# Edge rounds of a third of a batch, a fifth kv buffer, and q spread by one fp32 product

## The edit

The loop goes by rounds of one third. In round n TensorE spreads q for third n+1, VectorE forms the logits of third n, weighs third n-7 and adds third n-8; the steps between logits and weights of a batch are dealt out over fixed rounds. The kv ring has five buffers, and a batch's sums are stored five batches behind its load. q stays in fp32 and is spread by one fp32 product a slot, so the one-hot matrix is fp32 too, and the splitting of q into three pieces is gone from the set-up and the node phase. In layer 0 the running sums lie in a tile that is not in use yet.

```diff
-PIECES = 3
+PIECES = 1
...
-        q_sb = hold("q_sb", [P, PIECES, NT, HC], BF16)
+        q_sb = hold("q_sb", [P, PIECES, NT, HC])
...
-        def split_q(pool, first_taken, split, q_of, rest):
...
-        KV = 4
+        KV = 5
...
+        TO_WEIGH, TO_ADD = 7, 8
+        STORE_LAG = 5
...
-                to_edge = sb("to_edge", [P, 2, MOST, P], BF16)
+                to_edge = sb("to_edge", [P, 2, MOST, P])
...
+                rounds = range(NSUB * begin, NSUB * end + TO_ADD)
+                def behind(n, lag):
+                    return divmod(n - lag, NSUB) if NSUB * begin <= n - lag < NSUB * end else None
+                def ongoing(b):
+                    return begin <= b < end
...
-                    for b in range(begin, end + 3):
+                    for b in range(begin, end + STORE_LAG):
                         if b < end:
                             load(b)
-                        if b - 3 >= begin:
-                            store(b - 3)
+                        if b - STORE_LAG >= begin:
+                            store(b - STORE_LAG)
...
# TensorE
+                    spread_q(begin, 0)
+                    for n in rounds:
+                        i, third = divmod(n, NSUB)
+                        if third == 0 and ongoing(i - 1):
                             turn_logits(i - 1)
+                        if behind(n, -1):
+                            spread_q(*behind(n, -1))
+                        if third == 1 and ongoing(i - 1):
                             spread_ends(i - 1)
+                        if third == 1 and ongoing(i - 2) and i - 2 > begin:
+                            spread_factor(i - 2)
+                        if third == 2 and ongoing(i - 1):
                             spread_change(i - 1)
                             turn_ex(i - 1)
+                        if behind(n, TO_WEIGH):
+                            sum_slots(*behind(n, TO_WEIGH))
...
# VectorE
+                    make_to_edge(begin, 0)
+                    for n in rounds:
+                        i, third = divmod(n, NSUB)
+                        if behind(n, -1):
+                            make_to_edge(*behind(n, -1))
+                        if third == 0 and ongoing(i - 2):
+                            limits(i - 2)
+                        if third == 1 and ongoing(i - 2):
+                            factors(i - 2)
+                        if third == 1 and ongoing(i - 1):
                             segments(i - 1)
+                        if third == 2 and ongoing(i - 1):
                             maxima(i - 1)
+                        if behind(n, TO_WEIGH):
+                            make_to_node(*behind(n, TO_WEIGH))
+                            weigh(*behind(n, TO_WEIGH))
+                        if behind(n, 0):
+                            logits(*behind(n, 0))
+                        if behind(n, TO_ADD):
+                            b, j = behind(n, TO_ADD)
+                            if j == 0 and b > begin:
+                                rescale(b)
+                            add(b, j)
...
# ScalarE
+                    for n in rounds:
+                        i, third = divmod(n, NSUB)
+                        if behind(n, TO_WEIGH):
+                            put_weights(*behind(n, TO_WEIGH))
+                        if third == 0 and ongoing(i - 2):
+                            growth(i - 2)
+                        if third == 2 and ongoing(i - 1):
                             exponentials(i - 1)
                             take_ex(i - 1)
```

More of the change, by code:

```diff
@@ L173, in setup_phase @@
                 empty = sb("empty", [P, OUT])
-                q_rest = sb("q_rest", [P, 2, GROUP, HC])
                 slot_i = sb("slot_i", [P, SLOT_GROUPS], I32)
@@ L234, in setup_phase @@
                 product, projected, q_taken, stored = (sem(n) for n in ("product", "projected", "q_taken", "stored"))
-                q_split, emptied, empty_out, ended = (sem(n) for n in ("q_split", "emptied", "empty_out", "ended"))
+                emptied, empty_out, ended = (sem(n) for n in ("emptied", "empty_out", "ended"))
                 floats, rel_turned, rel_taken, src_turned, src_taken = (sem(n) for n in (
@@ L304, in _ @@
                     pool.wait_ge(slots_in, 16 * SLOT_GROUPS)
-                    split_q(pool, q_taken, q_split, lambda g: proj[:, ts(g, GROUP), Q0:K0], q_rest)
                 QUAD = 4
@@ L602, in edge_phase @@
                 carry = sb("carry", [P, OUT])
-                run = sb("run", [P, 2, BATCH, OUT])
+                if layer == 0:
+                    run = skip[:, :, :].rearrange("p i c -> p (i c)")[:, 0:2 * BATCH * OUT].rearrange("p (u s c) -> p u s c", u=2, c=OUT)
+                else:
+                    run = sb("run", [P, 2, BATCH, OUT])
                 wv = sb("wv", [P, 2, MOST, HEADS, CH + 1])
@@ L668, in _, with spread_q @@
                     regs = [pe.alloc_register(f"q_at_{layer}_{s}") for s in range(BATCH)]
-                    def spread_q(b, j, at):
+                    at = []
+                    def spread_q(b, j):
                         n = NSUB * b + j
+                        if j == 0:
+                            pe.reg_load(regs, q_at[0:1, slots_of(b)])
+                            at[:] = [pe.snap(r, min_val=0, max_val=(NT - 1) * HC) for r in regs]
                         pe.wait_ge(to_edge_made, n + 1)
@@ L720, in sum_slots @@
                         ins.then_inc(summed, 1)
[L722 to L727, removed]
-                            turn_logits(i - 1)
[L729 to L735, removed]
+                    spread_q(begin, 0)
+                    for n in rounds:
+                        i, third = divmod(n, NSUB)
+                        if third == 0 and ongoing(i - 1):
+                            turn_logits(i - 1)
+                        if behind(n, -1):
+                            spread_q(*behind(n, -1))
+                        if third == 1 and ongoing(i - 1):
                             spread_ends(i - 1)
-                        if new:
-                            spread_q(i, 1, at)
-                        if mid:
+                        if third == 1 and ongoing(i - 2) and i - 2 > begin:
+                            spread_factor(i - 2)
+                        if third == 2 and ongoing(i - 1):
                             spread_change(i - 1)
                             turn_ex(i - 1)
[L742 to L747, removed]
+                        if behind(n, TO_WEIGH):
+                            sum_slots(*behind(n, TO_WEIGH))
                 @block.vector
@@ L856, in add @@
                             ins.then_inc(added, 1)
[L858 to L865, removed]
-                            segments(i - 1)
[L867 to L871, removed]
-                            maxima(i - 1)
[L873 to L901, removed]
@@ new lines, in _ @@
+                    make_to_edge(begin, 0)
[8 more added lines that the diff above has]
+                        if third == 1 and ongoing(i - 1):
+                            segments(i - 1)
+                        if third == 2 and ongoing(i - 1):
+                            maxima(i - 1)
+                        if behind(n, TO_WEIGH):
[8 more added lines that the diff above has]
+                            add(b, j)
+                        if splits and third == 2 and i < n_parts:
+                            dve.wait_ge(w_topped, i + 1)
+                            if i >= 1:
+                                dve.wait_ge(w_out, 32 * i)
@@ L928, in _ @@
                         act.dma_start(w_raw[:, :], d["expert_w"][0]).then_inc(w_in, 16)
[L929 to L934, removed]
+                    for n in rounds:
[5 more added lines that the diff above has]
+                        if third == 2 and ongoing(i - 1):
                             exponentials(i - 1)
                             take_ex(i - 1)
[L937 to L940, removed]
+                        if splits and third == 0 and 1 <= i <= n_parts:
                             act.wait_ge(w_rested, i)
@@ L943, in _ @@
                             act.dma_start(w_lo_t[i - 1], w_rest[:, :].bitcast(F32)).then_inc(w_out, 16)
-                        if splits and i < n_parts:
-                            if i >= 1:
+                            if i < n_parts:
                                 act.dma_start(w_raw[:, :], d["expert_w"][i]).then_inc(w_in, 16)
+                        if splits and third == 1 and i < n_parts:
                             act.wait_ge(w_in, 16 * (i + 1))
@@ L969, in node_phase @@
                 kv_rows = sb("kv_rows", [P, 3, G, 2 * HC])
-                q_full = sb("q_full", [P, 3, G, HC])
-                q_rest = sb("q_rest", [P, 2, G, HC])
                 psT = [pb(f"psT{i}") for i in range(2)]
@@ L975, in node_phase @@
                     "w_in", "ones", "comb", "combined", "node_turned", "hT_ready", "product", "kv_taken", "rest_taken"))
```

(10 more changed lines are left out.)

## The computation

```python
q = (x @ Wq.T + bq).reshape(N, H, C)   # k, v alike
logits = (q[dst] * k[src]).sum(-1) * (1.0 / np.sqrt(C))
m = jax.ops.segment_max(logits, dst, num_segments=N)
e = jnp.exp(logits - m[dst])
denom = jax.ops.segment_sum(e, dst, num_segments=N)
alpha = e / (denom[dst] + 1e-16)
msg = v[src] * alpha[..., None]
out = jax.ops.segment_sum(msg, dst, num_segments=N).reshape(N, HC)
...
h = relu(conv(layernorm(x), 1)); h = relu(conv(h, 2))
x = x + sigmoid(h @ Wo.T + bo)
x = x + experts(layernorm(x))
```

## Baseline

| what | value |
|---|---|
| time, median of 3 (range) | 4364.72 us (4359.27 to 4379.72) |
| profiled execution: own time, span | 4350.83 us, 4348.8 us |
| TensorE busy, share of span | 2633.7 us, 61% |
| TensorE weight loads busy | 2321.0 us, 53% |
| VectorE busy | 2206.3 us, 51% |
| ScalarE busy | 796.0 us, 18% |
| GpSimd busy | 1892.7 us, 44% |
| stretch 1800 to 2400 us (second edge phase) | TensorE 300.85, VectorE 290.75, GpSimd 357.37 us; granted clock 0.50 |
| stretch 1550 to 1650 us (end of the first edge phase) | TensorE 58.01, VectorE 67.17, GpSimd 2.28 us; granted clock 0.50 |

### Profiler output for the unedited kernel

One profiled execution on the slowest core, in us unless ns is written; L12 is line 12 of the kernel. 1 busy time (PEld: TensorE's weight loads), 2 busy tenths in 40 slices (PEclk: granted clock), 3 DMA queues, 4 the chain that ended last, 5 costly groups with the idle time before them and its releaser, 6 DMA issues. The chain is left out here.

```text
span 4348.8 us, 53970 instructions
## 1 busy us (share of the span) xinstructions
PE 2633.7 (61%) x15561; PEld 2321.0 (53%) x15561; DVE 2206.3 (51%) x5968; ACT 796.0 (18%) x1665; POOL 1892.7 (44%) x1832
## 2 busy tenths in 40 slices
PE   5145555555555465155545554454562999999999
PEld 4034444454444454144444444444452888898898
DVE  6145656564454463145454445444563555555555
ACT  0000000000000002000000000000000666666665
POOL 2646667675666513666655666565530000000000
PEclk8555555555555555555555555555555999999999
DMA  5234444443333323133333433333335000000000
GB/s 172 67 77 113 111 117 115 113 115 83 82 78 79 78 58 81 48 80 79 79 77 79 84 82 78 77 79 78 78 68 161 9 18 18 10 9 18 18 10 9
DMA packets 370325, 313.79 MB, mean 72 GB/s; under 512 B 277755, under 2 KB 311443, under 8 KB 370048
## 3 DMA queue, kind: packets, MB, share of 16 engines
q1 hardware_dynamic: 289264, 159.56, 17.1%
q0 software_dynamic: 58432, 122.90, 10.8%
q10 hardware_dynamic: 22352, 27.74, 2.5%
HBM read 222.38 MB, written 87.67 MB: 71 GB/s over the span
## 5 line engine op out<-in xcount | busy, mean ns | idle before, releaser
L662 POOL DMA_INDIRECT kv<-kv_table,ix_all x1760 | 1834.2, 1042 | 1092.8 <-DVE wv L840 568.6
L718 PE MATMUL psP<-wv,to_node 128*128 128x68 f32 x3520 | 840.0, 418 | 375.4 <-issue 277.2
L718 PEld LDWEIGHTS psP<-wv,to_node 128*128 128x128 f32 x3520 | 785.4, 327 | 388.5 <-issue 372.7
L677 PE MATMUL psQ<-q_sb,to_edge 128*128 x5280 | 587.7, 235 | 563.7 <-issue 317.0
L677 PEld LDWEIGHTS psQ<-q_sb,to_edge 128*128 128x128 bf16 x5280 | 474.1, 114 | 693.1 <-issue 615.1
L855 DVE SCALAR_TENSOR_TENSOR run<-run,keep_all,psP 128x68 f32<-128x68 f32 x1672 | 475.5, 284 | 490.5 <-PE psP L718 307.7
L1528 DVE TENSOR_TENSOR hid_lo_x<-full_x,hid_hi_x 128x448 fp32r<-128x448 f32 x448 | 277.6, 623 | 294.1 <-ACT hid_hi_x L1409 289.7
L1212 POOL DMA_DIRECT2D x_x<-in_x x7 | 6.7, 951 | 886.8 <-DVE total_x L1572 800.4
L1409 ACT ACTIVATE full_x<-psH_x,offset_x,scale_x 128x448 f32<-128x448 f32 x448 | 332.4, 742 | 327.2 <-PE psH_x L1263 326.7
L686 PE MATMUL psL<-identity,logit 128*80 128x128 f32 x88 | 38.2, 434 | 514.3 <-DVE logit L770 505.6
L1409 ACT ACTIVATE hid_hi_x<-psH_x,offset_x,scale_x 128x448 fp32r<-128x448 f32 x448 | 332.7, 743 | 0.0
(11 more groups left out here) (258 smaller groups left out, 3747.7 us busy)
## 6 DMA issues: line engine op xcount, KB each, us to landing
run_table<-run SPq DMA_DIRECT2D x88, 680.0 KB
places<-place_table SPq DMA_DIRECT2D x88, 640.0 KB
kv<-kv_table,ix_all POOLq DMA_INDIRECT x1760
xT<-in_xT ACTq DMA_DIRECT2D x7, 896.0 KB, 7.0
x_sb<-in_x SPq DMA_DIRECT2D x7, 896.0 KB, 5.5
x_x<-in_x POOLq DMA_DIRECT2D x7, 896.0 KB, 5.8
out<-total_x SPq DMA_DIRECT2D x7, 896.0 KB, 4.6
w_raw<-in_expert_w ACTq DMA_DIRECT2D x24, 256.0 KB
```

The costliest lines, as they stand in the source:

```text
L662: pool.indirect_dma_start(kv[:, b % KV, s, :], None, kv_t, bass.IndirectOffsetOnAxis(ix_all[:, slots_of(b).start + s:slots_of(b).start + s ...
L677: ins = pe.matmul(psQ[n % 2][:, ts(i, HC)], to_edge[:, n % 2, i, :], q_sb[:, k, :, :].rearrange("p i c -> p (i c)")[:, bass.ds(at[s], HC)] ...
L718: ins = pe.matmul(psP[n % 2][:, ts(i, OUT)], to_node[:, n % 2, i, :], wv[:, n % 2, i, :, :].rearrange("p h c -> p (h c)"), start=True, sto ...
```

## Timing with the edit

Faster: a run takes 8.2% less time than it did.

The kernel after takes 4019.31 us (median of 10 runs, 3982.79 to 4073.43) where the kernel before took 4364.13 us in the same sessions: a ratio of 0.9176, 95% interval 0.9142 to 0.921, or some 360 us. The ratio leaves disturbed executions out; the profiled execution was one of the longer ones, 4069.81 us with a span of 4068.1 us, so the trace shows 280.7 us of the gain (4348.8 - 4068.1).

A forecast was written before the change was run, and what follows sets the result against it. The prediction took GpSimd's gathers to bound the edge phases, with the other engines able to keep up: 4,365 us less 569 us of waiting for buffers plus 125 us for unknowns gives about 3,920 us, range 3,740 to 4,150.

The forecast's parts named there:

- the gathers set the pace: In the two edge phases GpSimd's 1,760 gathers, 1,834.2 us busy, set the pace; unhindered, a batch of twenty needs 26.7 us, not 33.8.
- their wait for a buffer is the prize: GpSimd sat idle 568.6 us in the edge phases because the kv buffer it wanted was still being weighed.
- nearly all of the 569 us would go: GpSimd's wait for kv buffers in the edge phases, 568.6 us, should mostly vanish.
- 125 us for unknowns: Allowance of 125 us against the gain, for VectorE held by the store and PE running slowly while gathers run.
- the drains behind the last gathers, forecast to shorten slightly: The work left behind the last gather should shorten slightly; no size was given.
- compute takes about 24 us a batch: Other engines' batch without gathers: 21.0 us between logits products, plus perhaps 3 us for fp32 products and to_edge, under 26.7 us.
- The wait for the store, put at some microseconds: A batch's store now follows the masks' wait and may hold VectorE for some microseconds, covered by the 125 us.
- the fifth buffer gives the gathers lead: A fifth kv buffer gives gathers more lead, helping their 568.6 us wait mostly vanish; no separate size.
- TensorE is slow in part of each batch while gathers run: PE runs slowly in part of each batch while gathers run, unexplained; covered by the 125 us.
- The strongest way to be slower: Fp32 products and the store wait stretch a round beyond 12 us, compute 36 us a batch, near 4,480 us; slower given 0.06.

## Afterwards

### Why the prediction was right, and what it mis-sized

**The cause of the gain.** The change is 8.2% faster because GpSimd's gathers, which set the pace of the edge phases, are held back for 182.2 us in place of 568.6 us: VectorE, which frees their buffers, waits 524.8 us for TensorE's results in place of 1383.7 us. In the traces the stretches from first to last gather shrink by 292.5 us, the drains behind them grow by 23.1 us, and the rest of the program gives only 11.3 us. The largest share, not quite half, comes from the order in rounds: with it alone the kernel took 4179.12 us (3.65% less), VectorE waited 775.8 us for TensorE, and the gathers 414.3 us for a buffer. With the single fp32 product on top it took 4078.61 us (5.8% less); that product alone, 4280.32 us, was not clear of the spread. The fifth buffer brought the rest, 2.4 points by ratios of different sessions.

**That the gathers set the pace, and that their wait for a buffer is the prize: right.** From first to last gather the kernel after needs 29.8 us a batch, of which 20 x (1.087 + 0.30) = 27.7 us are the gathers' own and 2.1 us their wait. With 39 of 44 batches left ungathered in each layer it fell to 3643.34 us, so the gathers, by their own length and by what TensorE's late results beside them cost, still bound it.

**That nearly all of the 569 us would go, less 125 us for unknowns, to 3,920 us: the step that was mis-sized.** The median is 99 us above it. In the profiled execution (4069.81 us) what eats the gain comes to 297.7 us where 125 us were set aside. The gathers still wait 182.2 us. They also became longer, 1087 ns on average for 1042, which is 78.9 us, with 13.5 us more between them; neither was in a term. And the drains behind the last gathers, forecast to shorten slightly, grew by 23.1 us: in layer 0 from 78.8 us (1552.88 to 1631.66) to 94.0 us (1432.05 to 1526.07). That is the fifth buffer's doing and not the rounds': with the rounds alone this drain took 61.8 us, with the fifth buffer alone 90.0 us, as a ring of five leaves a batch more to work off.

**The gathers' length.** An undisturbed gather takes 0.95 us. Of the time beyond that, over nine tenths fall on gathers that overlap VectorE's fp32 to_node: 150.5 of 162.2 us in the kernel before, 228.6 of 241.1 us in the kernel after, summed over all gathers of each trace. One such pair from the timeline of the kernel before:

```profile
2358.74 1.08 DVE L831 TENSOR_TENSOR to_node<-columns,rel_all 128x896 f32<-128x896 f32 x1
2358.90 1.75 POOL L662 DMA_INDIRECT kv<-kv_table,ix_all  x1 [0.30 <-issue]
```

The gather takes 1.75 us and ends 0.83 us after VectorE's operation, as if it had begun anew there. In the kernel after the rounds put the weighing (wv) right behind to_node, which ends 0.53 us later, and the median of the long gathers ends 1.36 us after to_node, again 0.83 us after the last of the two; that, and more to_nodes that meet a running gather (276 gathers overlap one, where 232 did), made the gathers longer. Both operations read two inputs in SBUF, the on-chip memory that the engines share; the logits product kq, which reads one from there and one that TensorE wrote, follows at once and holds no gather further. The Trainium skill, page "SBUF — State Buffer", section "SBUF: two separate sides", says that VectorE and GpSimd share one pair of ports under an exclusive lock, which a VectorE operation with two inputs in SBUF takes against a GpSimd operation that reads SBUF, and that the loser waits until the other is done. What is held up here (1.75 against 0.95 us) agrees with that; that the lock is the reason was not tested by a run.

**That compute takes about 24 us a batch, 21.0 and some 3 for dearer parts: right by luck.** Without gathers the logits product recurs every 24.0 us, but 5.64 us of that are VectorE's wait for the store, which the prediction kept in its 125 us. The work itself takes 18.4 us, less than the old order's 21.0, though its parts are dearer: put alone into the old order, the fp32 product lengthened the batch without gathers from 21.0 to 23.2 us. So the order in rounds shortens a batch even where no gathers run, and no term had that. The wait for the store, put at some microseconds, was 484.4 us in all (249.7 + 234.7). It cost nothing that can be measured: with the store issued earlier it was gone and the kernel took 4027.07 us, while VectorE's waits for TensorE grew by 363.7 us.

**That the fifth buffer gives the gathers lead: wrong alone.** Alone it left their wait at 570.0 us and the kernel no faster (4388.94 us). With the rounds and the product in place it took their wait from 249.6 to 182.2 us.

**That TensorE is slow in part of each batch while gathers run, and can't be explained: right, and this was the core of the matter.** In the kernel before, TensorE's instructions came 0.70 us or twice that apart near the end of a batch's gathers, VectorE stood for 11.66 us, the ring filled, the gathers stopped for 9.65 us, and some 2 us after their stop TensorE was quick again. Slow starts are only one face of it: with the fp32 product alone a small product was done at 2201.95 us and the sums behind it by 2205.57 us, at the usual pace, and VectorE, waiting for the former, went on at 2215.93 us, 2.9 us after the last gather. What comes late is the result. The change waits less for it; with the rounds alone the ring still held gathers 85 times, for 414.3 us in all, and it took all three pieces to bring that to 22 times. What makes the results late, and why the rounds and the fp32 product suffer less from it, no run settles.

**The strongest way to be slower, rounds of 12 us, to 4,480 us:** it did not come; a round took 24.0 / 3 = 8.0 us without gathers. Its price was too low as well: 36 us a batch in place of 33.8 would add some 194 us over 88 batches, to about 4,560 us.

### What to carry to other kernels

Compare the time that the consumers need a batch while the loads run with the time that the loads need: where the consumers were the slower ones, a deeper ring alone did nothing (570.0 us of waiting with five buffers, 568.6 with four). Measure the consumers with the loads running, not in the drain: here they took 21.0 us a batch alone and 33.8 us beside the gathers. A new wait of 484 us on an engine that is not the bottleneck can be worth nothing; look at what bounds the stage before removing it.

### What the runs showed of the hardware that was not expected

While GpSimd issues indirect gathers, TensorE's results reach the engines that wait for them late, in some stretches and not in others. In the kernels before and after, TensorE's loads and products then start 0.70 us after one another or a multiple of that, where a pass otherwise takes 3.26 / 14 = 0.23 us. In the kernel with the fp32 product alone the products start and end at the usual pace, and VectorE, which waits for one of them, goes on 14 us later (done at 2201.95 us, taken at 2215.93 us). In the stretches shown it ends with the gathers, about 2 us after the last in the kernel before (2348.00 to 2349.95 us), 2.9 us with the fp32 product alone and 6 us in the kernel after (2207.00 to 2213.27), and the kernel without most of its gathers shows none behind the gathers' end. With the store issued earlier VectorE waited up to 41.9 us for one of TensorE's small products (the limit), where the kernel after waited 4.3 us for it at most. The granted clock was 0.50, the lower level of 1.2 GHz, throughout the edge phases of both kernels, in and out of these stretches, so the granted clock does not tell of them. The Trainium skill, page "SBUF — State Buffer", section "SBUF: two separate sides", says that TensorE's ports to SBUF contend with no other engine; no run here tests that, nor shows what it is that couples TensorE to the gathers.
